# Turned blocks' differences placed between the search moves, free PSUM banks for the last tiles' blocks, and the last sparse rows ahead of the norm

### Which function is being tuned?

```python
def _L0_attn_ref(x, w_gate, w_up, w_down):           # I = 1376, k = 688
    s = silu(einsum('bsh,ih->bsi', x, w_gate))
    _, idx = top_k(-abs(s), k)                       # the half with the smallest magnitude ...
    s = s.at[idx].set(0.0)                           # ... is set to zero, in each row
    s = s * einsum('bsh,ih->bsi', x, w_up)
    return einsum('bsi,hi->bsh', s, w_down)

def _autocorrelation(Q, K, V):                       # second layer: Q is x, K and V the context
    corr = ifft(fft(q) * conj(fft(k))).real
    w, idx = top_k(corr, 8); w = softmax(w)
    return sum(w[i] * v[minimum(idx[i] + pos, L - 1)] for i in range(8))

x = layernorm(x + _L0_attn_ref(x, ...))
x = layernorm(x + _L0_xattn_ref(x, ctx, ctx))
x = layernorm(x + _L0_ffn_ref(x, ...))               # x @ W.T + b, and a low-rank mixture of experts
```

### Which lines change?

- `st_bank`: in tiles 14 and 15 the second and third group are turned into PSUM banks of their own (0 and 1, then 4 and 5), and wait for the last SiLU instead of the group before.
- Steady rounds: the first difference (`split_sparse(0)`) stands ahead of the last count, not behind it.
- Round 1: the sparse rows of tile 0 come first, then the search, with one difference behind each of the first three moves; ScalarE's copies stand between its `weigh` calls to match. Rounds 14 and 15 are set out anew as well.
- Seam (round 16): `exact_search`, `sparsify` and the three differences stand ahead of the norm of tile 14 or between its two parts; all three groups are turned ahead of the down product. The high half of the feed-forward weights is copied ahead of the last tile's copies, and the low half on GpSimd is taken as soon as the last sparse rows are there, ahead of the norm's scaling of tile 14, and no longer in round 2 of the second layer.
- One more of the late weight pieces is copied by ScalarE instead of VectorE (`LATE`); GpSimd's first splits wait for VectorE's last weight difference; GpSimd and ScalarE swap the order of two splits at the seam.

```diff
--- before.py
+++ after.py
@@ -55,7 +55,7 @@
 
 RING = 5
 PIECES = 2 * KD + -(-KI // 2)
-LATE = range(2 * KD - 3, 2 * KD)
+LATE = range(2 * KD - 2, 2 * KD)
 
 
 
@@ -121,7 +121,7 @@
         ps = es.enter_context(nc.psum_tensor("ps", [P, 8, BANK], F32))
         ps_gate = ps[:, 0:NG].rearrange("p b n -> p (b n)")
         ps_up = ps[:, NG:2 * NG].rearrange("p b n -> p (b n)")
-        ps_down, ps_st = ps[:, 6], ps[:, 7]
+        ps_down, ps_st, ps_st_last = ps[:, 6], ps[:, 7], [[ps[:, 7], ps[:, 0], ps[:, 1]], [ps[:, 7], ps[:, 4], ps[:, 5]]]
         ps_q, ps_corr, ps_small, ps_sum = ps[:, 0], ps[:, 3], ps[:, 4], ps[:, 5]
         ps_wt, ps_h = ps[:, 6], ps[:, 7]
         ps_far = ps[0:1, 7, 0:1]
@@ -189,7 +189,6 @@
         wgt = sb("wgt", [P, TOPN, L])
 
         was = [sb(f"was{h}", [P, KD, P], F32R) for h in "hl"]
-        wfs = [wfs_high, sb("wfsl", [P, KD, D], F32R)]
 
 
         wb_raw = sb("wb_raw", [P, D])
@@ -207,6 +206,7 @@
         hraw = sb("hraw", [P, D])
         parts = sb("parts", [P, 2 * NT, E])
         z_all = sb("z_all", [P, NT, P])
+        wfs = [wfs_high, sb("wfsl", [P, KD, D], F32R)]
 
 
         magnitudes = sb("magnitudes", [P, 2 * NT, E])
@@ -428,6 +428,9 @@
             nc.tensor.matmul(out_ap, lhsT=a[0], rhs=b[1], start=False, stop=False)
             return nc.tensor.matmul(out_ap, lhsT=a[1], rhs=b[0], start=False, stop=stop)
 
+        def st_bank(t, r):
+            return ps_st_last[t - NT + 2][r] if isinstance(t, int) and t >= NT - 2 else ps_st
+
         def three_rows(banks, a, b, done):
 
             for k, (u, v) in enumerate(((0, 0), (0, 1), (1, 0))):
@@ -606,11 +609,14 @@
                     if isinstance(n, int) and n == 1 and r == 0:
                         pe.wait_ge(const_in, 16 * 2)
                     pe.wait_ge(sparse, n)
-                    wait(pe, st_hi, n * 3 - 3 + r)
-                    wait(pe, st_lo, n * 3 - 3 + r)
+                    if isinstance(n, int) and n >= NT - 1 and r > 0:
+                        pe.wait_ge(silu_done, NT)
+                    else:
+                        wait(pe, st_hi, n * 3 - 3 + r)
+                        wait(pe, st_lo, n * 3 - 3 + r)
                     for k in range(4 * r, min(4 * r + 4, KI)):
                         j = k % 4
-                        mm = nc.tensor.transpose(ps_st[0:rows(k), j * P:(j + 1) * P], cand[:, k * P:k * P + rows(k)], ident[:])
+                        mm = nc.tensor.transpose(st_bank(n - 1, r)[0:rows(k), j * P:(j + 1) * P], cand[:, k * P:k * P + rows(k)], ident[:])
                     mm.then_inc(st_done, 1)
 
                 def down(k0, k1):
@@ -633,8 +639,8 @@
                 if isinstance(n, int) and n == NT:
                     turn_sparse(0)
                     turn_sparse(1)
+                    turn_sparse(2)
                     down(0, 4)
-                    turn_sparse(2)
                     iteration2(*FIRST2[1], beside=lambda: down(4, KI))
                     return
                 late = isinstance(n, int) and n == 1
@@ -995,10 +1001,10 @@
                     k0, k1 = 4 * r, min(4 * r + 4, KI)
                     full = k1 if rows(k1 - 1) == P else k1 - 1
                     flat = [h[:, k0:full].rearrange("p k t -> p (k t)") for h in st]
-                    last = nc.vector.tensor_tensor(flat[1], ps_st[:, 0:(full - k0) * P], flat[0].bitcast(F32), ALU.subtract)
+                    last = nc.vector.tensor_tensor(flat[1], st_bank(t, r)[:, 0:(full - k0) * P], flat[0].bitcast(F32), ALU.subtract)
                     if full < k1:
                         part = slice(0, rows(full))
-                        last = nc.vector.tensor_tensor(st[1][part, full], ps_st[part, (full - k0) * P:(k1 - k0) * P],
+                        last = nc.vector.tensor_tensor(st[1][part, full], st_bank(t, r)[part, (full - k0) * P:(k1 - k0) * P],
                                                        st[0][part, full].bitcast(F32), ALU.subtract)
                     last.then_inc(st_lo, 1)
 
@@ -1031,14 +1037,14 @@
 
                 if isinstance(n, int) and n == NT:
                     search_end()
-                    norm1_stats()
                     exact_search()
                     sparsify()
+                    norm1_stats()
                     split_sparse(0)
+                    split_sparse(1)
+                    split_sparse(2)
+                    iteration2(*FIRST2[0])
                     norm1_apply()
-                    split_sparse(1)
-                    iteration2(*FIRST2[0])
-                    split_sparse(2)
                     iteration2(*FIRST2[1])
                     return
                 if not a:
@@ -1048,11 +1054,10 @@
                 if isinstance(n, int) and n == 0:
                     split_late(LATE[1])
                     search_start()
-                    split_late(LATE[2])
                     search_move(0)
-                    search_move(1)
                     dve.wait_ge(const_in, 16 * 2)
                     dve.wait_ge(exact_in, 16 * 2)
+                    search_move(1)
                     times_up(0)
                     times_up(1)
                     times_up(2)
@@ -1060,35 +1065,51 @@
                     search_move(3)
                     search_count()
                     return
+                if isinstance(n, int) and n == 1:
+                    search_end()
+                    exact_search()
+                    sparsify()
+                    search_start()
+                    times_up(0)
+                    times_up(1)
+                    times_up(2)
+                    search_move(0)
+                    split_sparse(0)
+                    search_move(1)
+                    split_sparse(1)
+                    search_move(2)
+                    split_sparse(2)
+                    search_move(3)
+                    search_count()
+                    return
                 search_end()
                 search_start()
-                if d:
-                    norm1_stats()
+                norm1_stats()
                 search_move(0)
                 exact_search()
                 search_move(1)
                 sparsify()
                 search_move(2)
-                soon = isinstance(n, int) and n == NT - 1
-                if soon:
+                if isinstance(n, int) and n == NT - 1:
                     split_sparse(0)
-                times_up(0)
-                if not soon:
+                    times_up(0)
+                    search_move(3)
+                    split_sparse(1)
+                    norm1_apply()
                     times_up(1)
                     times_up(2)
+                    search_count()
+                    split_sparse(2)
+                    return
+                times_up(0)
+                times_up(1)
+                times_up(2)
                 search_move(3)
-                if soon:
-                    norm1_apply()
-                    split_sparse(1)
-                    times_up(1)
-                    times_up(2)
+                split_sparse(0)
                 search_count()
-                if not soon:
-                    split_sparse(0)
-                    split_sparse(1)
+                split_sparse(1)
                 split_sparse(2)
-                if d and not soon:
-                    norm1_apply()
+                norm1_apply()
 
             def iteration2(m, q, a, b, c, d):
                 p = q % 2
@@ -1375,10 +1396,10 @@
                         act.wait_ge(gate_done, n * NG + 2 * NG)
                     k0, k1 = 4 * r, min(4 * r + 4, KI)
                     full = k1 if rows(k1 - 1) == P else k1 - 1
-                    last = nc.scalar.copy(st[0][:, k0:full].rearrange("p k t -> p (k t)"), ps_st[:, 0:(full - k0) * P])
+                    last = nc.scalar.copy(st[0][:, k0:full].rearrange("p k t -> p (k t)"), st_bank(t, r)[:, 0:(full - k0) * P])
                     if full < k1:
                         part = slice(0, rows(full))
-                        last = nc.scalar.copy(st[0][part, full], ps_st[part, (full - k0) * P:(k1 - k0) * P])
+                        last = nc.scalar.copy(st[0][part, full], st_bank(t, r)[part, (full - k0) * P:(k1 - k0) * P])
                     last.then_inc(st_hi, 1)
 
                 def weigh(k):
@@ -1393,51 +1414,60 @@
                         for j in pieces:
                             high(j)
 
-                if isinstance(n, int) and n == NT:
-                    copy_st(0)
-                    copy_st(1)
-                    copy_st(2)
-                    iteration2(*FIRST2[1])
-                    act.wait_ge(ffn_in, 16)
-                    nc.scalar.copy(wfs[0][:], wf_raw[:]).then_inc(ffn_hi, 1)
-                    return
-                first = isinstance(n, int) and n == 0
                 if gate_next:
                     split_x_gate(n + 1)
-                if a:
+                if isinstance(n, int) and n == 0:
                     weigh(0)
                     weights(2 * KD)
```

(54 more changed lines are left out.)

### What did one profiled run look like?

The page is one execution under the profiler, slowest core; times in us unless marked ns, Lnnn a source line. Parts: engine busy times, 40 slices in busy tenths (PEclk is TensorE's granted clock), DMA queues, the critical chain, the costliest instruction groups (busy, mean ns, idle before and its releaser), DMA issues.

```text
span 671.1 us, 10620 instructions
## 1 busy us (share of the span) xinstructions
PE 617.2 (92%) x3088; PEld 476.4 (71%) x3088; DVE 502.7 (75%) x1390; ACT 310.5 (46%) x520; POOL 222.0 (33%) x279
## 2 busy tenths in 40 slices
PE   6986999999999999999999986959999999998695
PEld 5774888888888888887887864736676777765462
DVE  5776867777777777687687687677889888886476
ACT  5753444444543543553544543334455454533126
POOL 0532110111111111111111004365768677755405
PEclk9996999999999999999999999888999999999888
DMA  8501001001001001001001007452444434230006
GB/s 361 182 16 32 16 17 32 16 17 32 16 16 31 16 16 31 16 16 31 16 16 32 0 20 218 123 147 80 111 115 111 120 98 128 74 95 0 1 0 251
DMA packets 23666, 44.70 MB, mean 67 GB/s; under 512 B 5232, under 2 KB 6128, under 8 KB 23632
## 3 DMA queue, kind: packets, MB, share of 16 engines
q1 hardware_dynamic: 23632, 44.30, 21.9%
HBM read 23.31 MB, written 4.19 MB: 41 GB/s over the span
## 4 chain that ended last, share of the span: by engine, by line
PE 41%; DVE 29%; issue 17%; ACT 5%; POOL 4%; DMA 1%; DVEq 1%; ACTq 0%; SPq 0%; POOLq 0%
PE ps L427 6%; PE ps L429 6%; PE ps L428 6%; PE ps L765 4%; PE ps L787 4%; DVE search L916 4%; PE ps L436 4%; PE ps L730 3%; DVE cand L940 3%; DVE eights L936 3%; DVE cand L932 3%; PE ps L613 2%; ACT side L1388 2%; PE ps L752 2%; PE ps L739 2%
## 5 line engine op out<-in xcount | busy, mean ns | idle before, releaser
L1388 ACT ACTIVATE side<-mag,search 128x1376 int8<-128x1376 f32 x64 | 92.4, 1444 | 77.7 <-DVE search L916 43.7
L1583 POOL TENSOR_TENSOR stl<-x_all,sth 128x512 fp32r<-128x512 f32 x15 | 20.3, 1352 | 172.6 <-ACT sth L1353 172.6
L998 DVE TENSOR_TENSOR stl<-ps,sth 128x512 fp32r<-128x512 f32 (+1 forms) x48 | 28.8, 601 | 62.9 <-ACT sth L1381 37.5
L427 PE MATMUL ps<-wdh,sth 128*128 128x512 f32 (+1 forms) x176 | 74.2, 421 | 0.0
L429 PE MATMUL ps<-wdh,stl 128*128 128x512 f32 (+1 forms) x176 | 71.5, 406 | 0.0
L428 PE MATMUL ps<-wdl,sth 128*128 128x512 f32 (+1 forms) x176 | 71.2, 405 | 0.0
L427 PE MATMUL ps<-wuh,xsh 128*128 128x512 f32 (+1 forms) x180 | 68.2, 379 | 0.4 <-POOL xsl L1583 0.4
L1378 ACT CAST sth<-ps 128x512 fp32r<-128x512 f32 (+1 forms) x48 | 24.7, 515 | 94.1 <-PE ps L613 94.0
L427 PE MATMUL ps<-wgh,sth 128*128 128x512 f32 (+1 forms) x180 | 68.1, 379 | 0.0
L428 PE MATMUL ps<-wgl,sth 128*128 128x512 f32 (+1 forms) x180 | 66.9, 372 | 0.0
L429 PE MATMUL ps<-wuh,xsl 128*128 128x512 f32 (+1 forms) x180 | 66.7, 371 | 0.0
(11 more groups left out here) (214 smaller groups left out, 1525.3 us busy)
## 6 DMA issues: line engine op xcount, KB each, us to landing
vhat<-vhat SPq DMA_DIRECT2D x32, 256.0 KB, 3.7
x_all<-xT_dram SPq DMA_DIRECT2D x16, 256.0 KB, 2.5
x_all<-x_dram SPq DMA_DIRECT2D x16, 256.0 KB, 2.7
cx<-ctx_in_dram SPq DMA_DIRECT2D x16, 256.0 KB, 2.8
khat<-vhat SPq DMA_DIRECT2D x32, 128.0 KB, 2.0
khat<-vhat SPq DMA_DIRECT2D x64, 64.0 KB, 2.0
out_dram<-tout SPq DMA_DIRECT2D x16, 256.0 KB, 2.1
x_all<-w_gateT_dram SPq DMA_DIRECT2D x4, 688.0 KB, 6.7
```

The costliest lines, as they stand in the source:

```text
L427: nc.tensor.matmul(out_ap, lhsT=a[0], rhs=b[0], start=start, stop=False)
L998: last = nc.vector.tensor_tensor(flat[1], ps_st[:, 0:(full - k0) * P], flat[0].bitcast(F32), ALU.subtract)
L1388: nc.scalar.activation(side[:], mag[:, p], ACT.Sign, bias=thr[:], scale=-1.0, accum_out=balance[:]).then_inc(balanced, 1)
L1583: return nc.gpsimd.tensor_tensor(out_ap, raw, hi.bitcast(F32), ALU.subtract)
```

### What were the times without the change?

| | before |
|---|---|
| time, median of 3 runs (lowest to highest) | 672.05 us (669.25 to 675.2) |
| time of the profiled execution | 673.37 us |
| its span in the profile | 671.1 us |
| mean granted TensorE clock | 0.966 |
| TensorE matmul busy | 617.2 us (92%) |
| VectorE busy | 502.7 us (75%) |
| ScalarE busy | 310.5 us (46%) |
| GpSimd busy | 222.0 us (33%) |

### What did the forecast say?

TensorE was taken to set the pace in the steady loop, with the money at the two ends where it stands still. Gains 2.5 + 6.5 + 5 + 3 = 17 us, 672 - 17 = 655, with half clock 656; range 649 to 664.

### Did it help?

Run time went down by 2.9%.

The changed kernel took 652.94 us (median of 4 runs, 652.16 to 653.66) beside 672.05 us of the kernel before: a ratio of 0.9714, with an interval of 0.9669 to 0.9759, or 19 us less. The profiled execution took 653.66 us, with a span of 651.8 us.

What follows compares the result with a forecast made beforehand.

Steps and rivals of the forecast that it cites:

- the four places: Where gains were forecast: steady loop 2.5 us, first tiles 6.5, last tiles' turning 5, GpSimd's feed-forward subtraction 3.
- The start: Tiles 1 and 2: sparse-row wait of 1.99 us goes, 6.21 falls to some 1.5, 1.5 new; net -6.5 us.
- The steady rounds: Steady loop: first difference ahead of the final count takes nearly all of TensorE's 2.7 us wait; -2.5 us.
- The seam: Tiles 14 and 15: 1.49 us waits go, 4.41 us sparse-row wait falls by some 2, earlier cross product; -5 us.
- The feed-forward half: Second layer: moving GpSimd's 4.54 us subtraction removes TensorE's 2.68 us wait for picked weights; -3 us, norm 14's delay covered.
- The clock: Whole kernel: a little likely lost to half clock after the remaining gaps, so 656 us instead of 655.
- The strongest way to slower: 13 steady tiles: later count pushes the search, 1.49 us late each; 21 us with half clock, 676 us; slower 0.03.

Runs made afterwards that it cites:

- run 35: Not a run label: the text says TensorE "had run 35 matmuls" behind the second turned weights, in 8.03 us before the change and 5.60 us after.

### Why was the prediction right, and which of its terms were not?

The prediction was 656 us, range 649 to 664; the time came out at 652.94. Direction, range and the four places were right; that the time came so close is in part luck. Of its terms, one was a good half of what was measured, one about twice the size, and one had the wrong sign; the errors partly cancelled.

**The main cause.** (Round n of the first layer turns the sparse rows of tile n - 1.) TensorE sets the pace of this kernel, and the change takes away four kinds of gaps in which it stood: 12.0 of the 19.3 us that the span lost are its standing time, the rest is busy time of the same matmuls, part of it by a higher clock. Its lead over the kernel before grows by 6.9 us up to the end of round 2 (1.8 of them ahead of round 1), 4.8 in the steady rounds, 2.5 in the seam up to the first turned weights (those by which the second layer mixes the values of tile 0), 2.7 up to the second, and 2.8 right behind them. The two halves were run apart: with the new orders of rounds 1 to 14 alone the kernel took 664.47 us beside 672.46 (ratio 0.9879), with the seam alone, all that changes from round 15 on, 665.77 (0.9905). These are 8.1 and 6.4 us by the ratios, 14.5 together, where the whole change gave 19.2. The 4.7 us between them are about what the intervals of the three ratios allow, some 3 us each, and neither half had the moved weight piece. So each half pays without the other; that they also help each other a little is neither shown nor excluded.

**The start: forecast 6.5 us, 6.9 measured.** The forecast had TensorE's wait of 1.99 us for the sparse rows go, 6.21 us between the first two turned groups of round 1 shrink to about 1.5, and a new wait of about 1.5 us in round 2. These add up to 5.2 us; what the rest of its 6.5 was to come from, it did not say. In the trace these waits gave 4.4 us (0, 1.49 and 2.27 us are left of them). The clock gave 0.6: 2.2 us won in round 1, where half clock behind the long wait went, and 1.6 lost behind the new wait in round 2. And 1.8 us lay ahead of round 1, whose first product began at 31.25 us instead of 33.04. So the two gaps of round 1 were sized rightly, the new wait came out at 2.27 us instead of 1.5, and that the sum agrees is luck.

The 1.8 us need not be the change's: the weight piece that moved to ScalarE was not run alone. With it, the first product of round 1 began at 31.25, 32.56 and 32.40 us in three traces, without it between 32.33 and 33.51 in five; the means lie 0.7 us apart, and one run differs from another by more than that.

What the forecast did not see is that this gain can be lost again in round 2. With the new round 1 alone (sparse rows first, one difference behind each of three search moves) the kernel took 672.27 us beside 673.03, a ratio of 0.9984 whose interval holds 1. In round 2 VectorE's count of 1.65 us still stood ahead of the first difference, TensorE waited 3.69 us for it, and the lead of 7.3 us shrank to 1.9. With the first difference ahead of the count as well, that wait was 2.31 us and 6.3 us of lead stayed. Of these 4.4 us, the shorter wait is 1.4; the other 3.1 are half clock that the second trace does not show, half of it in round 1, where the two kernels have the same order. The changed kernel ran round 2 at half clock too. So the reorder of the steady rounds is shown to keep 1.4 us of the start's gain, and whether it keeps more stays open. The times leave it open as well: 1.1 us for the new round 1 alone, 3.8 for the steady reorder alone, 8.1 for both, each uncertain by 2 to 3 us.

**The steady rounds: forecast 2.5 us, 4.8 measured.** The forecast added up the idle time that the waits of TensorE name, 2.7 us over 10 rounds, 0.27 each. The engine in fact lost 0.41 us from its last gate product to the turned blocks, 0.57 us instead of 0.16. A product is shown as busy for 0.32 us, its successor starts 0.16 us behind it in an unbroken stream, and a wait counted from the shown end misses the difference. With nothing but the first difference moved ahead of the count, a round shrank from 24.72 to 24.25 us. The Trainium skill, TensorE: Matmul & The Clock Gate, "Step-by-step: what each phase is for", says that back to back the end of one matmul overlaps the next, which an isolated matmul can't do; the rows agree, with 0.32 us shown and 0.16 us between starts.

**The seam: forecast 5 us, 2.5 measured up to the first turned weights.** The forecast counted both gaps of 1.49 us, in tiles 14 and 15. In tile 14 the gap went, but the down product behind it now waits 1.05 us for the same difference. From the first to the third group it took 6.98 us before, partly at half clock, and 5.02 after, at full clock; three traces with one bank and full clock took 5.41 to 5.44, so the free banks and the new order of that round are worth 0.4 us there, and the clock made the rest. Neither lasts, as TensorE then waits for the last sparse rows, which come from VectorE: its lead was 11.7 us at the first group of round 15, 13.7 at the third, and 13.0 when those rows came. VectorE began that last selection 8.97 us behind the first group of round 15, before 9.07. In the changed kernel it stood 0.55 us for the low half of the transform table, whose high half ScalarE could only copy once the load had landed. The timeline of ScalarE and of VectorE in the changed kernel:

```profile
393.21 0.51 ACT L1463 CAST dftsh<-dft_raw 128x384 fp32r<-128x384 f32 x1 [1.86 <-DMA dft_raw<-dft_dram]
...
393.76 0.56 DVE L1224 TENSOR_TENSOR dftsl<-dft_raw,dftsh 128x384 fp32r<-128x384 f32 x1 [0.55 <-ACT dftsh L1463]
394.24 1.58 DVE L938 SCALAR_TENSOR_TENSOR cand<-below,mag 128x1376 f32<-128x1376 int8 x1
```

In tile 15 the three groups are turned in one go, but the product needs the first difference all the same: from the first group to the product it took 2.61 us instead of 3.35, and 3.27 with the seam alone, where the blocks ran at full clock and the product waited 1.84 us. From there to the first turned weights TensorE won 1.2 us. The norm's statistics, 1.7 us before, left the way of the sparse rows; these were done 20.7 us behind the first group of round 15 before and 19.4 after, so 1.3 us of that was won. In the four traces with the old order it was 19.9 to 20.7 us, in the four with the new one 17.9 to 19.8. So of the forecast's 5 us, 2.5 came: 1.3 by the earlier sparse rows and 1.2 in tile 15, while the gap of tile 14 gave nothing that lasts. An engine's gap is worth something only if the next thing it needs comes sooner too.

**The feed-forward half: forecast 3 us, 2.7 measured.** With GpSimd's subtraction of 4.58 us put back, the stretch between the first two turned weights grew by 2.76 us. (Its span was 3.1 us longer, but that run was already 1.3 us behind at the first group of round 15.) Whether the norm of tile 14 that it now delays, and the load behind that, are covered in full stays open: from the end of the cross product to the first turned weights it took 12.0 us in the changed kernel (409.73 to 421.73) and 11.3 with the subtraction put back (409.63 to 420.96).

**The clock: forecast a loss of 1 us, 2.4 gained.** Behind the second turned weights, TensorE had run 35 matmuls in 8.03 us at a granted clock of 0.66; after the change they took 5.60 us at 1.00. This belongs to the seam's new order: with the seam alone, and with the feed-forward half put back, that stretch was also at 1.00. In the four traces with the old seam TensorE waited 2.50 to 2.85 us for the second weights, and its turning of the normed tile behind them took 1.11 us, half clock; in the four with the new seam, whole or in part, it waited 1.51 us or not at all, and the turning took 0.66. That the shorter wait kept the clock fits these rows, but no run changed that wait alone.

**The strongest way to slower did not come.** The later count did not make the next sparse rows late: from 90 to 365 us the changed kernel shows no wait of TensorE at all.

### What carries over to other kernels?

An early gain only lasts if the next round can take up the work as early: here 7.3 us of lead shrank to 1.9 in one round. So follow the lead from round to round, not only past the gap that was closed, and when two traces differ, take out first what ran at another clock: of the 4.4 us that a second reorder seemed to keep, 3.1 were clock. Price a short gap of a busy TensorE by the spacing of starts, with and without it, and not by the idle time in a wait's bracket. Where a gap ahead of another wait is closed, look which engine ends the second wait; if that one starts no sooner, the gain stays there.

### What did the runs show of the hardware?

- The same gap was followed by either clock. Behind waits of 2.40 and 2.39 us for the first difference in round 1, the turned group took 1.04 us in one kernel and 0.63 in another, though both have the same order up to there; behind 2.27 and 2.31 us in round 2 it took 0.96 and 0.63. That is 1.6 us by the third group of round 2: 4.83 us from the second group in the one (75.41 to 80.24, granted clock 0.65), 3.26 in the other (77.56 to 80.82, granted clock 1.00). The Trainium skill, TensorE: Matmul & The Clock Gate, "What's actually happening", says that the point at which the clock changes varies from run to run; these rows agree.
- Small VectorE instructions stretched where GpSimd was subtracting two tiles. In the last selection, an operation on 8 values a partition took 0.95 us in the changed kernel and 0.17 us in the one with the feed-forward half put back, where it fell just between two subtractions of GpSimd (one ended at 399.00, the next began at 398.96 us); both lines are of the timeline of VectorE:

```profile
398.64 0.95 DVE L944 SCALAR_TENSOR_TENSOR eights<-eights 128x8 f32<-128x8 f32 x1
```

```profile
398.94 0.17 DVE L944 SCALAR_TENSOR_TENSOR eights<-eights 128x8 f32<-128x8 f32 x1
```

  In the first, GpSimd's subtraction ran from 398.28 to 399.57 us, and the operation ended at 399.59. The Trainium skill, SBUF — State Buffer, "SBUF: two separate sides", says that the two engines share a pair of ports, which one of them holds for a whole instruction while the other is blocked, where VectorE's operation is in a mode that uses two ports or has two inputs in SBUF. The operation here has two such inputs, and the rows agree. With such meetings the last sparse rows moved by 1.5 us from one trace to the other: they were done 19.4 us behind the first group of round 15 in the changed kernel and 17.9 with the feed-forward half put back.
